# An attention and mixture-of-experts kernel: three score bank pairs in every block, the other matmuls in one bank, a split finish and a prologue that scales tokens once

### Which function is being tuned?

```python
def attention(x, Wq, Wk, Wv, gq, gk, Wo, bo, ln_w, ln_b):      # x comes in layer-normed once already
    x_norm = layernorm(x) * ln_w + ln_b
    q, k = l2norm(split_heads(x_norm @ Wq)), l2norm(split_heads(x_norm @ Wk))
    v = split_heads(x @ Wv)
    align = einsum('bhtd,bhsd->bhts', q, k)
    resonance = sigmoid((align - 0.29514) * 15.0)
    modulation = resonance * (q @ gq)[..., :, None] * (k @ gk)[..., None, :]
    collapse = einsum('bhts,bhsd->bhtd', modulation, v)
    return merge_heads(collapse) @ Wo + bo

def ffn(x):
    xn = layernorm(x) * gamma + beta
    topv, topi = top_k(softmax(xn @ router_w), 2)
    comb = one_hot_sum(topi, topv / topv.sum())
    out = sum(comb[:, e:e+1] * swiglu(xn, gate_up_w[e], down_w[e]) for e in range(8))
    return out + swiglu(xn, shared_gate_up_w, shared_down_w)   # swiglu: silu(clip(gate, -10, 10)) * up @ down

x = x + layernorm(attention(layernorm(x), ...))
x = x + layernorm(ffn(layernorm(x)))
```

### What was edited?

Score banks: all rounds from round 9 of block 0 to the end take the three pairs in turn. UO holds nothing else in blocks 1 to 3. All other matmuls of those blocks (gate, up, outputs, turned tiles, shared output, router, ranks, projection) go to GB, and each waits for the reader of the one before. In a round with two parts the second is put behind the value matmuls. The units move from rounds 20 to 57 to rounds 22 to 57, turning, routing and ranking move back by one round each, and the fourth gate row of a block is made in round 60 and not 63. In VectorE's order the split of the rows goes ahead of the places, an output ahead of the low part, and the finish of a block becomes two parts, in rounds 17 and 19.

Prologue: the token is scaled by both layer norms at once before the projection. TensorE adds the bias by a matmul of its own (lnb_all) into each projection, and the product of k with gk comes out of the same matmul as 16 more columns. VectorE's scaling of q and k, and its product and sum with gk, go.

```diff
-OUT_ROUND, TURN_ROUND, ROUTE_ROUND, RANK_ROUND, SHARED_ROUND, FINISH_ROUND = 1, 7, 8, 10, 13, 17
-FIRST_UNIT, LAST_UNIT = 20, 57
+OUT_ROUND, TURN_ROUND, ROUTE_ROUND, RANK_ROUND, SHARED_ROUND = 1, 8, 9, 11, 14
+SUM_ROUND, FINISH_ROUND = 17, 19
+FIRST_UNIT, LAST_UNIT = 22, 57
+GATE_ROUNDS = (ST - 1, 2 * ST - 1, 3 * ST - 1, LAST_UNIT + LAG)
...
-    return (n - 2 * WIDE_FROM) % 3 if 2 * WIDE_FROM <= n < 2 * WIDE_TO else n % 2
+    return (n - 2 * WIDE_FROM) % 3 if n >= 2 * WIDE_FROM else n % 2
...
         def up_bank(i, u):
-            return S[:, 1, :] if late(i) and u % 2 else UB
+            return (S[:, 1, :] if u % 2 else UB) if late(i) else GB[:]
         def y_bank(i, u):
-            return (AV[:] if late(i) and u % 2 == 0 else OB)[:, 0:D]
+            return ((OB if u % 2 else AV[:]) if late(i) else GB[:])[:, 0:D]
...
                 for j in range(SUB):
                     wait(pe, raw_ready, max(b * SUB + j - 1, 0))
-                    nc.tensor.matmul((GB, OB)[j % 2][:, 0:3 * D], hT[:, j * P:(j + 1) * P], w_qkv[:],
-                                     start=True, stop=True).then_inc(qkv_mm, 1)
+                    bank, h, n = (GB, OB)[j % 2], hT[:, j * P:(j + 1) * P], 2 * D + H
+                    nc.tensor.matmul(bank[:, 0:n], lnb_all[:], w_qkv[:, 0:n], start=True, stop=False)
+                    nc.tensor.matmul(bank[:, 0:n], h, w_scaled[:], start=False, stop=True)
+                    nc.tensor.matmul(bank[:, n:NQKV], h, w_qkv[:, n:NQKV], start=True, stop=True).then_inc(qkv_mm, 1)
...
                 for k in range(first, ROUNDS):
+                    parts = [(u, part) for u in range(NU) for part in (0, 1, 2) if experts and unit_round(u, part) == k]
                     scores(i, k)
...
-                        for u in range(NU):
-                            for part in (0, 1, 2):
-                                if unit_round(u, part) == k:
-                                    reader = gate_up(i, u, part, reader)
+                    for u, part in parts[:1]:
+                        readers = unit_part(i, u, part, readers)
...
                     if k > 0:
                         values(i, k - 1)
                     elif i > 0:
                         values(i - 1, ROUNDS - 1)
+                    for u, part in parts[1:]:
+                        readers = unit_part(i, u, part, readers)
...
             def unit(b):
-                for j in range(SUB):
-                    dve.wait_ge(raw_ready, b * SUB + j + 1)
-                    v.scalar_tensor_tensor(
-                        out=qk[:, :, j * D:(j + 1) * D], in0=raw[b % 2][:, j, 0:2 * D].rearrange("p (w n) -> p w n", w=2),
-                        scalar=fac2[:, b * SUB + j:b * SUB + j + 1], in1=b_qk[:].rearrange("p (w n) -> p w n", w=2),
-                        op0=ALU.mult, op1=ALU.add).then_inc(qk_ready, 1)
-                link(v.tensor_tensor(gk_prod[:], unit_k, gk, ALU.mult))
-                link(v.tensor_reduce(gk_s[:], gk_prod[:], AX_X, ALU.add))
...
+                link(v.tensor_tensor(gk_heads, raw[b % 2][:, :, 2 * D:2 * D + H], rn_heads[:, :, H:2 * H], ALU.mult))
+                link(v.tensor_tensor(gk_heads, gk_heads, fac2[:, b * SUB:(b + 1) * SUB].unsqueeze(2).to_broadcast([P, SUB, H]), ALU.mult))
...
+                            rows_split(i)
                         if k == RANK_ROUND:
                             places(i, link)
-                            rows_split(i)
                             shared_in(i)
+                        if k == SUM_ROUND and i > 1:
+                            sum_up(i - 1, link)
                         if k == FINISH_ROUND and i > 1:
                             finish(i - 1, link)
```

More of the change, by code:

```diff
@@ L36 @@
 FC = F // P
+NQKV = 3 * D + H
 NT = 15
@@ L86 @@
             ("square", 3), ("turn", 2), ("rounds", 2), ("high", 3), ("rounds", 3), ("turn", 3)]
-WIDE_FROM, WIDE_TO = 9, 60
+WIDE_FROM = 9
 def score_pair(n):
-    return (n - 2 * WIDE_FROM) % 3 if 2 * WIDE_FROM <= n < 2 * WIDE_TO else n % 2
+    return (n - 2 * WIDE_FROM) % 3 if n >= 2 * WIDE_FROM else n % 2
 def scores_before(n):
-    return max([m + 1 for m in range(n) if score_pair(m) == score_pair(n)], default=0)
+    return max([m + 1 for m in range(max(n - 40, 0), n) if score_pair(m) == score_pair(n)], default=0)
 def unit_round(u, part):
@@ L206, in build @@
             x_sb = scratch("x_sb", [P, ST, D])
[L207 removed]
+            w_qkv = scratch("w_qkv", [P, NQKV])
+            w_scaled = scratch("w_scaled", [P, 2 * D + H])
             lnb_all = scratch("lnb_all", [P, P])
[L209 removed]
             ssq = scratch("ssq", [P, NQK])
@@ L218, in build @@
         raw = [m.rearrange("p (s n) -> p s n", s=SUB)
-               for m in (pwork[:, TB:4 * TB], coll[:, 0:3, :].rearrange("p g t -> p (g t)"))]
+               for m in (pwork[:, TB:TB + SUB * NQKV], coll[:].rearrange("p g t -> p (g t)")[:, 0:SUB * NQKV])]
+        heads = [m[:, :, 0:2 * D].rearrange("p s (n d) -> p s n d", d=HD) for m in raw]
         q_out = y_tok[:].rearrange("p n s d -> p (n s d)").bitcast(F16).rearrange("p (g t) -> p g t", g=NG)
-        qk = pwork[:, 4 * TB:6 * TB].rearrange("p (w n) -> p w n", w=2)
         sq = pwork[:, 6 * TB:8 * TB].rearrange("p (n d) -> p n d", d=HD)
@@ L329, in up_bank, with shared_bank @@
         def up_bank(i, u):
-            return S[:, 1, :] if late(i) and u % 2 else UB
+            return (S[:, 1, :] if u % 2 else UB) if late(i) else GB[:]
+        def shared_bank(i):
+            return UB if late(i) else GB[:]
         def y_bank(i, u):
-            return (AV[:] if late(i) and u % 2 == 0 else OB)[:, 0:D]
+            return ((OB if u % 2 else AV[:]) if late(i) else GB[:])[:, 0:D]
         def tile_bank(i, t):
-            return S[:, 2 + t % 2, :].bitcast(F16)[:, 0:2 * P] if late(i) else OB.bitcast(F16)[:, (2 + t % 2) * 2 * P:(3 + t % 2) * 2 * P]
+            return S[:, 2 + t % 2, :].bitcast(F16)[:, 0:2 * P] if late(i) else GB[:].bitcast(F16)[:, (2 + t % 2) * 2 * P:(3 + t % 2) * 2 * P]
         def turned_with(u):
@@ L785, in values, with free, gate_rows, project_first @@
                 mm.then_inc(av_mm, 1)
-            def gate_rows(i, g, before):
-                pe.wait_ge(*before)
+            def free(readers):
+                for s, value in readers:
+                    wait(pe, s, value)
+            def gate_rows(i, g, readers):
+                free(readers)
                 if i == 0 and g == 0:
-                    pe.wait_ge(setup, 8)
+                    pe.wait_ge(setup, 7)
                 nc.tensor.matmul(GB[:], gm_a[:], qT[:, g, :], start=True, stop=False)
                 nc.tensor.matmul(GB[:], gm_b[:], qT[:, g, :], start=False, stop=True).then_inc(gateb_mm, 1)
-            def project_first(i, g, bank_reader):
+            def project_first(i, g, readers):
                 if g == 0:
-                    pe.wait_ge(*bank_reader)
+                    free(readers)
                     if i == 0:
                         pe.wait_ge(in_w, 2 * 16)
-                        pe.wait_ge(sig_done, 2 * WIDE_TO)
                 pe.wait_ge(coll_ready, i * NG + g + 1)
                 for j in range(SUB):
-                    nc.tensor.matmul(OB[:, j * D:(j + 1) * D], coll[:, g, j * P:(j + 1) * P], wo_sb[:, g, :],
+                    nc.tensor.matmul(GB[:, j * D:(j + 1) * D], coll[:, g, j * P:(j + 1) * P], wo_sb[:, g, :],
                                      start=g == 0 and j == 0, stop=False)
@@ L826, in route @@
                 for j in range(SUB):
-                    mm = nc.tensor.matmul(OB[:, j * E:(j + 1) * E], xnT[:, j * P:(j + 1) * P], rws[:], start=True, stop=True)
+                    mm = nc.tensor.matmul(GB[:, j * E:(j + 1) * E], xnT[:, j * P:(j + 1) * P], rws[:], start=True, stop=True)
                 mm.then_inc(router_mm, 1)
@@ L835, in rank @@
                     for m in range(j + 1):
-                        nc.tensor.matmul(OB[:, j * E:(j + 1) * E], under if m == j else ones, mask[:, m, :], start=m == 0, stop=m == j)
+                        nc.tensor.matmul(GB[:, j * E:(j + 1) * E], under if m == j else ones, mask[:, m, :], start=m == 0, stop=m == j)
                 for m in range(SUB):
-                    mm = nc.tensor.matmul(OB[:, SUB * E:(SUB + 1) * E], ones, mask[:, m, :], start=m == 0, stop=m == SUB - 1)
+                    mm = nc.tensor.matmul(GB[:, SUB * E:(SUB + 1) * E], ones, mask[:, m, :], start=m == 0, stop=m == SUB - 1)
                 mm.then_inc(rank_mm, 1)
@@ L870, in expand, with gate @@
                 return mm
-            def gate_up(i, u, part, gate_reader):
+            def gate(i, u, readers):
                 n, m = (i - 1) * NU + u, (i - 1) * NT + u - 1
[L875 to L899, removed]
-                expand(up_bank(i, u), u, m, 1).then_inc(up_mm, 1)
-                return gate_reader
@@ L903, in hidden_out, with up @@
-            def hidden_out(i, u):
+                free(readers)
+                if u == 0:
```

(140 more changed lines are left out.)

67 lines of the change are left out of this document (28 added, 39 removed).

### Where does the old version spend its time?

The page is one execution under the profiler, slowest core; times in us unless marked ns, Lnnn a source line. Parts: engine busy times, 40 slices in busy tenths (PEclk is TensorE's granted clock), DMA queues, the critical chain, the costliest instruction groups (busy, mean ns, idle before and its releaser), DMA issues.

```text
span 752.4 us, 15215 instructions
## 1 busy us (share of the span) xinstructions
PE 628.7 (84%) x5866; PEld 252.6 (34%) x5866; DVE 431.5 (57%) x1126; ACT 569.3 (76%) x661; POOL 161.8 (22%) x149
## 2 busy tenths in 40 slices
PE   3477999999889999998889999989899999317840
PEld 2232211113214444442134444421344444106740
DVE  6997176811734555527655455376455553686963
ACT  2579899998998888879988888899788888004520
POOL 1123000000042122140412222404121123142442
PEclk9679999999999999999999999999999999657995
DMA  9500002600045445120444442103544431038931
GB/s 329 206 29 30 33 4 82 271 22 8 1 149 171 124 142 147 48 61 1 150 162 123 140 147 72 50 12 122 157 144 120 132 95 41 16 112 274 291 106 38
DMA packets 47640, 82.02 MB, mean 109 GB/s; under 512 B 5457, under 2 KB 25169, under 8 KB 47569
## 3 DMA queue, kind: packets, MB, share of 16 engines
q1 hardware_dynamic: 45088, 76.31, 31.4%
q0 software_dynamic: 2048, 4.20, 1.9%
q10 hardware_dynamic: 432, 0.54, 0.3%
HBM read 64.58 MB, written 16.45 MB: 108 GB/s over the span
## 4 chain that ended last, share of the span: by engine, by line
PE 29%; DVE 8%; ACT 5%; issue 4%; DMA 2%; POOL 2%; SPq 0%; POOLq 0%; DVEq 0%
PE AV L783 11%; PE UO L857 6%; PE S L769 6%; ACT res L658 4%; PE GB L857 3%; DVE work L1253 2%; DVE work L1260 1%; PE UO L806 1%; DMA gu_ring<-gu_dram 1%; POOL y_tok L564 1%; POOL xs_dram L551 1%; DVE work L1386 1%; DMA xs_dram<-xrow,slot 1%; PE UO L852 1%; DVE work L1291 0%
## 5 line engine op out<-in xcount | busy, mean ns | idle before, releaser
L658 ACT ACTIVATE res<-S 128x1024 f32<-128x1024 f32 x478 | 464.2, 1046 | 56.9 <-PE S L769 55.0
L783 PE MATMUL AV<-res,vg 128*8 128x512 f32 x2048 | 294.2, 599 | 0.9 <-DVE coll L1139 0.9
L769 PE MATMUL S<-qT,kT 32*128 32x512 f16 x956 | 140.6, 388 | 19.0 <-ACT res L658 14.9
L579 POOL TENSOR_TENSOR work<-work 128x512 f32<-128x512 f32 x64 | 82.0, 1282 | 274.5 <-DVE work L1260 274.4
L769 PEld LDWEIGHTS S<-qT,kT 32*128 32x128 f16 x956 | 37.2, 91 | 245.8 <-ACT res L658 197.6
L632 ACT ACTIVATE work<-work,scl 128x512 f32<-128x512 f32 x64 | 46.2, 722 | 44.9 <-DVE work L1253 44.8
L551 POOL DMA_INDIRECT xs_dram<-xrow,slot x32 | 31.6, 987 | 216.6 <-issue 216.6
L1253 DVE TENSOR_SCALAR work<-GB,scl 128x512 f32<-128x512 f32 x56 | 45.3, 809 | 52.0 <-PE GB L857 52.0
L1260 DVE SCALAR_TENSOR_TENSOR work<-work,scl,UO 128x512 f32<-128x512 f32 x56 | 41.7, 745 | 44.1 <-PE UO L857 43.7
L1404 DVE TENSOR_SCALAR gate_q<-GB 128x512 f32<-128x512 f32 x16 | 11.1, 692 | 88.4 <-PE GB L794 88.4
L1272 DVE TENSOR_TENSOR hid_lo<-work,hid_hi 128x512 f16<-128x512 f32 x64 | 53.8, 841 | 3.2 <-ACT hid_hi L648 1.6
(11 more groups left out here) (210 smaller groups left out, 611.9 us busy)
## 6 DMA issues: line engine op xcount, KB each, us to landing
gu_ring<-gu_dram SPq DMA_DIRECT2D x60, 512.0 KB, 3.6
dn_ring<-dn_dram SPq DMA_DIRECT2D x60, 256.0 KB, 3.3
work<-in_gu SPq DMA_DIRECT2D x8, 512.0 KB, 10.4
gu_dram<-gu_ring SPq DMA_DIRECT2D x8, 512.0 KB, 2.7
ys_dram<-work SPq DMA_DIRECT2D x60, 64.0 KB, 2.6
work<-in_down SPq DMA_DIRECT2D x8, 256.0 KB, 10.9
dn_dram<-dn_ring SPq DMA_DIRECT2D x8, 256.0 KB, 2.9
work<-xs_dram SPq DMA_DIRECT2D x4, 448.0 KB, 5.0
```

Of the source, the lines that this page charges most:

```text
L579: nc.gpsimd.tensor_tensor(hid[u % 2], prod[u % 2], sg[u % 2], ALU.mult).then_inc(hid_ready, 1)
L658: nc.scalar.activation(res[:, k % 2, 2 * half:2 * half + 2, :].rearrange("p h t -> p (h t)"), score_banks(i, k, half).rearrange("p h t -> ...
L769: mm = nc.tensor.matmul(banks[:, j % 2, :], kT[r, g, s * P:(s + 1) * P], qT[r, g, :], start=True, stop=True)
L783: mm = nc.tensor.matmul(AV[32 * j:32 * j + HD, :], vg[:, s, G * g + j, :], res[:, k % 2, j, :], start=s == 0, stop=s == ST - 1)
```

### How long did it take before?

| what | value |
|---|---|
| median of 3 runs | 756.92 us |
| profiled execution, its own time | 754.22 us |
| profiled span | 752.4 us |
| mean granted TensorE clock | 0.937 of full speed |
| busy: PE, ACT, DVE, POOL | 628.7, 569.3, 431.5, 161.8 us |
| sigmoid of scores (L658), 478 on S and 34 on UO | 464.2 and 39.9 us busy |
| value matmuls (L783) | 294.2 us busy |
| score matmuls on S (L769) | 140.6 us busy |
| clip of a gate product, DVE (L1253) | 809 ns each |
| product with an up product, DVE (L1260) | 745 ns each |
| squares of 1024 values in the prologue, ACT (L608), at 46.31 us | 1.06 us |
| 12 matmuls of one gate part (L857) at 409.12 us | 0.84 us |

### What happened to the run time?

New time over old: 0.9758, so faster.

The changed kernel takes 737.89 us (median, 736.76 to 738.87) against 756.07 us: ratio 0.9758, 95% interval 0.9738 to 0.9778. The profiled span falls from 752.4 to 734.6 us. The granted TensorE clock rises from 0.937 to 0.953 of full speed.

The account below looks back on a forecast made before the run. The prediction took TensorE to set the pace in blocks 1 to 3 where the experts' units run. From 757 us it added 3 for those blocks and took off 7 (prologue) and 1 (tail): 752 us, range 741 to 763.

Parts of the forecast that it names:

- blocks 1 to 3 slower by 3 us in sum: Blocks 1 to 3: gains and costs of the new banks and rounds come out near +1 us each, +3 us together.
- the prologue: Before the blocks: VectorE loses up to 3.9 us per token group, but the projection grows; counted as -7 us.
- the tail: End of the kernel: wins about 1 us, as the scatter no longer waits behind the places for its rows.
- The ring of three pairs: Score banks, blocks 1 to 3: little more than the buffer of one more sigmoid, about 1 us per block.
- The single bank: Blocks 1 to 3: TensorE waits for readers some six times per block, about 0.5 us each, 3 us per block.
- The later start: Units two rounds later: the wait for first tiles goes, about 2 us per block won, about 1 us lost.
- The 27 us that the forecast feared: Strongest way to a slower time: single-bank waits in most of 45 parts, 0.2 us each over three blocks; 770 us.

### Why was the prediction wrong?

The prediction was 752 us with a range from 741 to 763; the kernel takes 737.9. It forecast a fall of 4 to 5 us, a quarter of the true 18. The direction came right by luck: the forecast had blocks 1 to 3 slower by 3 us in sum and took its fall from the prologue (7 us) and the tail (1 us). In the traces blocks 1 to 3 win 15.0 us, and the new prologue alone wins nothing.

**The main cause of the measured outcome** is the third pair of score banks in blocks 1 to 3 (of four blocks with 64 rounds each), with the later start of the experts' units (round 22 and not 20) as the second. The path in three steps: the kernel before takes 756.6 us; with the new rounds alone 747.2 (-9.4); with all the rest of the change on top (single bank, new order of TensorE's and VectorE's work, new prologue), but two score pairs in blocks 1 to 3, 762.0 (+14.8); with the third pair 737.9 (-24.1). All eight PSUM banks are in use before, so the third pair needs the others' matmuls in one bank, and the two belong together: the exchange nets 9.3 us, as much as the later start. From the other side, the exchange without the later start gives 741.9 us (-14.7), and the later start on top of it 4.

**The ring of three pairs gives about 1 us per block, since it takes no work from TensorE.** This step failed. The third pair gives 8.2 us per block: 2.5 us in rounds 0 to 15 and 5.7 in the rest. The prediction read TensorE's busy time (53.64 of 55 us) as work that it could not do faster, and concluded that scores came late because TensorE had too much of it. In rounds 32 to 47 of a block the same 443 matmuls show 39.91 us busy before and 37.64 after, and 39.34 when only the third pair is taken from the changed kernel. A set of four score matmuls whose second half waits for a sigmoid to free its banks runs its halves one behind the other, 0.77 us, and not side by side, 0.40 us. That time looked like matmuls. The waits stood in the rows of the weight loads, 14.4 us over 22 waits in that stretch, mostly under running matmuls. And ScalarE's 3.5 us of gaps in rounds 0 to 15 of block 2, where it sets the pace, were not priced by themselves: they fell to 1.3 us.

**The single bank costs 3 us per block, some six waits of 0.5 us.** The mechanism is right, and so is the size of one wait (0.3 to 0.6 us). There are more of them: in rounds 16 to 63 of block 2 the changed kernel has 13 waits on that bank for VectorE, 6.3 us in sum, also behind gate rows and outputs; the kernel before with the new rounds has two waits for VectorE's reads there, 1.0 us. Against that kernel, the rest of the change with two pairs costs 0, 1.8, 2.3 and 2.1 us in the four stretches of block 2, 6.2 us per block. How much of it is the single bank and how much the new order of the work wasn't run apart. The term was half of what it should be. The 27 us that the forecast feared, with waits in most parts, did not come: the traces show 18.5 us more over the three blocks, of which 2.6 us come back ahead of block 1 and 2.0 in the tail, and the third pair pays for the rest.

**The later start wins 2 us per block and costs 1.** The net of 3 us for three blocks was 9.4 us. The cost is right (1.0 us in rounds 48 to 63). The gain was given the wrong cause. The prediction saw a wait of 1.1 us for the first tiles of tokens of one block to land. In blocks 2 and 3 VectorE's finish of an earlier block (the weighted sum of its experts' outputs and a layer norm) held back the copy of the first turned tiles, TensorE waited up to 3.13 us, and then ran at a granted clock of 0.57 for 3.4 us. With the finish cut to one addition, rounds 16 to 31 of block 3 fell from 43.6 to 39.1 us and the kernel from 756.2 to 750.6. Block 1 has no finish, and 39.4 us there stood beside 42.2 and 43.6 for the same work, a sign that was in the trace.

**The prologue wins 7 us.** It wins nothing: with the new prologue alone the kernel takes 756.9 us, ratio 1.0016 (0.9997 to 1.0035). Taking 3.9 us per token group from VectorE only made it wait, 5.12 us in the last group, for ScalarE's squares. These stand behind a projection with more columns and behind sigmoids, and start 0.15 us earlier than before (59.99 against 60.14 us). The prediction did name that path ("on the way to the squares"), and still counted 4 us for one early group, 1 for each of two more and little or nothing for the last, which make 6 and not 7. With the new prologue alone the sums of squares start 2.4 us earlier in group 1 (32.63 against 35.06 us), and 0.2 us earlier in group 3 (61.09 against 61.31): the later groups gave it back.

**The tail wins 1 us.** Near: from the last collapse (VectorE's last read of the value sums) to the end the time fell from 110.6 to 108.8 us in the traces, and to 108.9 in the changed kernel with two pairs. Which edit does it wasn't run alone.

**The split of the finish**, which the forecast gave no term, did nothing to be seen: in the trace after, the sum (from 362.71 us) and the rest (to 371.86 us) still run as one piece, as VectorE has nothing to do between rounds 17 and 19.

### What carries over to other kernels?

A busy share near 100% does not show that an engine has no slack: compare the length of the same group of instructions where nothing waits (0.40 us for four score matmuls here) with its length in the stretch in question (up to 0.77 us), and read the waits of the weight loads. Where two engines hand buffers to each other and each also has work of its own, a third buffer can be worth far more than its one extra step: 8 us of 156 per block here, against the 6 us that the rest of the change cost with everything else in one bank. Compare stretches that do the same work (rounds 16 to 31 of block 1 with those of block 3): the difference of 4 us between them was a stall with a name, and the clock that fell behind it made a wait of 3 us cost over 4.

### What was not expected of the hardware?

In blocks 1 to 3 of all seven traces TensorE has eight waits of more than 1 us. Seven of them, of 1.15 to 3.84 us, were followed by some microseconds at or near half the clock: the next value matmuls took 1.90 us and not 1.04. Two are in the kernel before (1.15 us in block 2, 3.13 in block 3), two in the changed kernel with the old rounds (3.84 and 3.69), one with the finish cut short (1.47), and two with the new prologue alone (3.11 in blocks 2 and 3). The eighth, 1.21 us for tiles in block 1 with the new prologue alone, was not: the next value matmuls took 1.04 us and the granted clock stayed at 1.00. So the length of one wait does not decide it, and what does is open. Waits of up to 0.6 us on the single bank had no such effect: the granted clock stays at 1.00 through blocks 1 to 3 of the changed kernel.
